# A second lead tile in the head, fewer half-exact tiles, and the value fold split between head and loop

## What was changed

- The first load brings tiles 0 and 1; both are normalised and transposed ahead of group 0's other three tiles. Tile 1's first key half stands directly behind tile 0's.
- wv is loaded right behind context groups 0 and 1; its first half is folded in the head, between tiles 1 and 2, its second half in tile 16. The bridge of four warming products, and three more behind tile 1, go.
- Group 1 is normalised half by GpSimd and half by ScalarE, and split in GpSimd's head. Tiles 3 and 4 become split tiles.
- The exact half remains only in tiles 38 and 42 (and from 46 on); tiles 6, 10, ... 34 are split whole.
- GpSimd's dequantising and decay work goes behind its last kn_lo. The query path starts five tiles earlier, or four.
- The tail gets one more warming product in four places.

```diff
-X_AT, Q_AT, QT_AT, V_AT = 6, 12, 16, 20
+X_AT, Q_AT, QT_AT, V_AT = 1, 8, 12, 16
...
-BRIDGE = 4
...
-FIRST_SPLIT = 1 + GROUP
+FIRST_SPLIT = 3
+HALF_FROM = TILES - 13
...
-            return (group_of(s) % RING, place_of(s)) if s else (LEAD, 0)
+            return (group_of(s) % RING, place_of(s)) if s > 1 else (LEAD, s)
...
-            return (group_of(s) % 2, place_of(s))
+            return (group_of(s) % 2, place_of(s)) if s > 1 else (2, s)
...
-            return 0 if place_of(s) != 1 and s <= WHOLE_UNTIL else HALF
+            return HALF if s > WHOLE_UNTIL or (place_of(s) == 1 and s >= HALF_FROM) else 0
...
+        def z_split_count(group):
+
+            return 1 if group == 1 else 2 if group == 0 else group + 1
...
         def _(sp):
             sp.dma_start(cst_col[:, :], cols_consts).then_inc(in_small, 16)
-            sp.dma_start(ctx_s[:, LEAD, 0:1, :], ctx_v[:, 0:1, :]).then_inc(ctx_in[LEAD], 16)
-            for g in range(2):
-                sp.dma_start(ctx_s[:, g, :, :], ctx_v[:, 1 + GROUP * g:1 + GROUP * (g + 1), :]).then_inc(ctx_in[g], 16)
+            sp.dma_start(ctx_s[:, LEAD, 0:2, :], ctx_v[:, 0:2, :]).then_inc(ctx_in[LEAD], 16)
+            sp.dma_start(ctx_s[:, 0, 1:GROUP, :], ctx_v[:, 2:1 + GROUP, :]).then_inc(ctx_in[0], 16)
+            sp.dma_start(ctx_s[:, 1, :, :], ctx_v[:, 1 + GROUP:1 + 2 * GROUP, :]).then_inc(ctx_in[1], 16)
+            sp.dma_start(wv_s[:, :], wv).then_inc(in_wv, 16)
             sp.wait_ge(ctx_in[0], 16)
             sp.wait_ge(ctx_in[1], 16)
-            sp.dma_start(wq_s[:, :], wq).then_inc(in_wq, 16)
-            sp.dma_start(w1_s[:, :], w1).then_inc(in_pool_w, 16)
-            sp.dma_start(fc1_q[:, :], fc1).then_inc(in_pool_w, 16)
-            sp.dma_start(fc2_q[:, :, :], fc2.rearrange("(c p) n -> p c n", c=MC)).then_inc(in_pool_w, 16)
...
             load(2)
+            sp.dma_start(wq_s[:, :], wq).then_inc(in_wq, 16)
             sp.dma_start(sel[:, :], chunk_select).then_inc(in_tail_w, 16)
             sp.dma_start(biasT[:, :], bias_rows).then_inc(in_bias, 16)
-            sp.dma_start(wv_s[:, :], wv).then_inc(in_wv, 16)
             sp.dma_start(wo_s[:, :, :], wo.rearrange("(c p) n -> p c n", c=PAIRS)).then_inc(in_tail_w, 16)
             sp.dma_start(w2_s[:, :, :], w2.rearrange("(c p) n -> p c n", c=MC)).then_inc(in_tail_w, 16)
             for n, w in enumerate((wqT, wkT, wvT, woT)):
                 sp.dma_start(attn_w[:, n, :], w).then_inc(in_tail_w, 16)
+            sp.dma_start(w1_s[:, :], w1).then_inc(in_pool_w, 16)
+            sp.dma_start(fc1_q[:, :], fc1).then_inc(in_pool_w, 16)
+            sp.dma_start(fc2_q[:, :, :], fc2.rearrange("(c p) n -> p c n", c=MC)).then_inc(in_pool_w, 16)
+            sp.dma_start(row[:, :], rows.partition_broadcast(P)).then_inc(in_row, 16)
...
-            first_z(LEAD, range(1), -1)
-            first_z(0, range(GROUP), 0)
-            pool.dma_start(row[:, :], rows.partition_broadcast(P)).then_inc(in_row, 16)
-            pool.wait_ge(one_zero_ready, 2)
...
+            first_z(LEAD, range(2), -1)
+            pool.wait_ge(one_zero_ready, 2)
+            z_shift(0, first=1)
+            first_z(0, range(1, GROUP), 0)
+            z_shift(1)
+            first_z(1, range(2), 1)
+            z_split(1)
+            z_split(0, first=FIRST_SPLIT - 1)
...
-            early_weights = {1: (0,), 2: (1,), 3: (2, 3), 4: (4,), 5: (5,), 6: (6,), 7: (7,)}
-            for s in range(1, TILES):
+            for s in range(2, TILES):
                 group, place = group_of(s), place_of(s)
-                if s == 1:
-                    z_shift(1)
-                    weight_extra(0)
-                    continue
+                if place == 2 and 0 < group < GROUPS - 2:
+                    z_shift(group + 2)
+                if s == X_AT + 3:
+                    pool.wait_ge(x_stat, 3)
+                    nc.gpsimd.tensor_scalar(xq[:, :], xs[:, :], x_mv[:, 0:1], x_r[:, 1:2],
+                                            ALU.subtract, ALU.mult).then_inc(xq_ready, 1)
...
                 if is_split(s - 1):
                     kn_low(s - 1)
-                if s == 2 or (place == 0 and 0 < group < GROUPS - 1):
+                if place == 0 and 0 < group < GROUPS - 1:
                     z_split(group + 1)
-                for j in early_weights.get(s, ()):
-                    weight_extra(j)
                 if s >= LATE:
                     residual_extra(s - LATE)
+            for j in (4, 5, 6, 7, 0, 1, 2, 3):
+                weight_extra(j)
...
-                elif s in (V_AT, V_AT + GROUP):
-                    half = (s - V_AT) // GROUP
+                elif s in (1, V_AT):
+                    half = min(s - 1, 1)
...
-            group_std(LEAD, 1, -1)
-            for half in range(2):
+            def weight_high(half):
                 act.wait_ge(wkf_ready, half + 1)
-                nc.scalar.activation(wk_hi[:, half * HALF:(half + 1) * HALF], k_ps[0][:, half, :],
+                nc.scalar.activation(wk_hi[:, half * HALF:(half + 1) * HALF], k_ps[1][:, half, :],
                                      ACT.Copy).then_inc(wk_hi_ready, 1)
-                if half == 0:
-                    group_std(0, GROUP, 0)
...
+            group_std(LEAD, -1, end=2)
+            weight_high(0)
             zT_high(2, 1, end=1)
-            zT_high(0, 2, end=1, bank=7)
-            square(0, 0)
+            group_std(0, 0, first=1)
+            weight_high(1)
+            zT_high(2, 2, first=1, end=2, bank=7)
+            square_half(0, 0, 0)
+            square_half(0, 0, 1)
+            norm(0, 0, 0)
             zT_high(0, 3, first=1)
-            norm(0, 0, 0)
             norm(0, 0, 1)
             act.wait_ge(z_ready, 1 + GROUP)
...
                 if s == 1:
-                    group_std(1, GROUP, 1)
+                    group_std(1, 1)
+                if s == 3:
+                    group_std(2, 2)
...
-                if group == 0 and place < 2:
-                    make_z(1, range(2 * place, 2 * place + 2))
+                if s == 1:
+                    make_z(1, range(2, GROUP))
...
-            def rstd(slot, count, group):
+            def rstd(slot, group, first=0, end=GROUP):
 
                 dve.wait_ge(std_ready, group + 2)
-                nc.vector.reciprocal(ln_r[:, slot, 0:count], ln_std[:, slot, 0:count]).then_inc(r_ready, 1)
...
+                nc.vector.reciprocal(ln_r[:, slot, first:end], ln_std[:, slot, first:end]).then_inc(r_ready, 1)
+
+            def lead_scalars():
+
+                dve.wait_ge(r_ready, 1)
+                nc.vector.tensor_tensor(ln_mr[:, LEAD, 0:2], mv[:, LEAD, 0:2, 0], ln_r[:, LEAD, 0:2],
                                         ALU.mult).then_inc(mr_ready, 1)
-                if between:
-                    between()
-                dve.wait_ge(mr_ready, group + 2)
-                nc.vector.tensor_scalar(ln_c[:, slot, 0:count], ln_mr[:, slot, 0:count], -1.0, 1.0,
+                dve.wait_ge(mr_ready, 1)
+                nc.vector.tensor_scalar(ln_c[:, LEAD, 0:2], ln_mr[:, LEAD, 0:2], -1.0, 1.0,
                                         ALU.mult, ALU.add).then_inc(zc_ready, 1)
...
+            dve.wait_ge(ctx_in[LEAD], 16)
+            stats(LEAD, range(2))
+            dve.wait_ge(bn_ready, 2)
+            aggregate(LEAD, range(2))
             nc.vector.tensor_copy(ident_r[:, :], ident).then_inc(ident_ready, 1)
-            dve.wait_ge(ctx_in[LEAD], 16)
-            stats(LEAD, range(1))
-            dve.wait_ge(bn_ready, 1)
-            aggregate(LEAD, range(1))
+            rstd(LEAD, -1, end=2)
+            lead_scalars()
             dve.wait_ge(ctx_in[0], 16)
-            stats(0, range(0, 2))
-            rstd(LEAD, 1, -1)
-            stats(0, range(2, 3))
-            z_scalars(LEAD, 1, -1, between=lambda: stats(0, range(3, GROUP)))
+            stats(0, range(1, GROUP))
             dve.wait_ge(bn_ready, 1 + GROUP)
-            aggregate(0, range(GROUP))
+            aggregate(0, range(1, GROUP))
...
                 dve.wait_ge(wk_hi_ready, half + 1)
-                nc.vector.tensor_tensor(wk_lo[:, half * HALF:(half + 1) * HALF], k_ps[0][:, half, :],
+                nc.vector.tensor_tensor(wk_lo[:, half * HALF:(half + 1) * HALF], k_ps[1][:, half, :],
...
             weight_low(0)
-            rstd(0, GROUP, 0)
-            z_scalars(0, GROUP, 0)
+            rstd(0, 0, first=1)
             zT_low(2, 1, end=1)
             weight_low(1)
-            zT_low(0, 2, end=1, bank=7)
+            zT_low(2, 2, first=1, end=2, bank=7)
             dve.wait_ge(ctx_in[1], 16)
             stats(1, range(0, 2))
             head_sums(0, 0, 0, 0)
+            stats(1, range(2, GROUP))
             head_sums(0, 0, 0, 1)
+            inverse(0, 0, 0)
+            normalise(0, 0, 0, 0)
             zT_low(0, 3, first=1)
-            inverse(0, 0, 0)
             inverse(0, 0, 1)
-            normalise(0, 0, 0, 0)
             normalise(0, 0, 0, 1)
```

(162 more changed lines are left out.)

8 lines of the change are left out of this document (1 added, 7 removed).

## The computation

```python
# x: (1, 64, 128) queries; ctx: (1, 6272, 128) context; 16 heads of 64; all float32
Kn = Vn = layernorm(ctx) * ln1_g + ln1_b;  Qn = layernorm(layernorm(x)) * ln1_g + ln1_b
q, k, v = heads(Qn @ wq), heads(Kn @ wk), heads(Vn @ wv)
out = (l2norm(q) @ l2norm(k).T) @ v          # no softmax: = qn @ (kn.T @ v)
x1 = ... + out @ wo + bo; then gelu MLP (w1, w2); 
x2 = x1 + retention attention(layernorm(x1)) # 16 heads of 8, decay, causal
x3 = x2 + 0.5 * silu MLP(layernorm(x2))      # int32 weights dequantised with scales
```

## The kernel as it stood

| | |
|---|---|
| measured time, median of 3 | 193.63 us |
| the profiled execution: its time, its span | 194.71 us, 192.8 us |
| PE / DVE / ACT / POOL busy | 183.8 / 163.8 / 149.4 / 126.6 us |
| PE idle ahead of the transposes of group 1 (L918, 21.67 us), released by POOL z_lo | 1.58 us |
| granted TensorE clock, 20 to 24 us; 24 to 28 us; 28 to 170 us | 0.89; 0.68; 1.00 |
| granted TensorE clock, 176 to 178 us; 178 to 180 us | 0.69; 0.50 |
| last normalising of tile 0 ends (L707) | 13.6 us |
| one key product in the loop (PE, step from one to the next) | 0.23 us |
| POOL per group beside kn_lo: z_hi, z_lo, ln_mr and ln_c | 0.62, 1.30, 0.20 and 0.20 us |

### Profiler output for the unedited kernel

One profiled execution on the slowest core, in us unless ns is written; L12 is line 12 of the kernel. 1 busy time (PEld: TensorE's weight loads), 2 busy tenths in 40 slices (PEclk: granted clock), 3 DMA queues, 4 the chain that ended last, 5 costly groups with the idle time before them and its releaser, 6 DMA issues.

```text
span 192.8 us, 2988 instructions
## 1 busy us (share of the span) xinstructions
PE 183.8 (95%) x862; PEld 131.6 (68%) x862; DVE 163.8 (85%) x460; ACT 149.4 (77%) x384; POOL 126.6 (66%) x129
## 2 busy tenths in 40 slices
PE   7999699989999999999999999999999999998884
PEld 2555455758767787687777887778777787585443
DVE  2799869999999999899899999999999999632461
ACT  3466658889899898998999989999899798227131
POOL 1322924997959779869698897988979989200000
PEclk9999979999999999999999999999999999998899
DMA  6599401001001001010020100000000000000000
GB/s 184 186 367 344 124 3 56 0 0 54 2 0 54 5 2 54 0 54 3 0 54 0 23 35 3 0 0 0 0 3 0 3 0 0 0 3 0 0 0 10
DMA packets 5905, 7.85 MB, mean 41 GB/s; under 512 B 497, under 2 KB 3449, under 8 KB 5889
## 3 DMA queue, kind: packets, MB, share of 16 engines
q1 hardware_dynamic: 5376, 6.26, 10.7%
q0 software_dynamic: 144, 0.85, 1.2%
q10 hardware_dynamic: 368, 0.56, 0.9%
HBM read 7.63 MB, written 0.03 MB: 40 GB/s over the span
## 4 chain that ended last, share of the span: by engine, by line
PE 73%; DVE 14%; ACT 4%; POOL 3%; DMA 2%; issue 2%; SPq 0%; POOLq 0%; ACTq 0%; DVEq 0%
PE ps L946 10%; PE ps L948 9%; PE ps L947 9%; PE ps L983 7%; PE ps L975 7%; PE ps L974 7%; PE ps L970 5%; PE ps L959 4%; PE ps L918 4%; DVE n L691 4%; DVE kn L707 3%; DMA ctx_s<-in_ctx 2%; PE ps L989 2%; DVE bn L657 1%; POOL z_lo L398 1%
## 5 line engine op out<-in xcount | busy, mean ns | idle before, releaser
L406 POOL TENSOR_TENSOR kn_lo<-kn,kn_hi 128x1024 fp32r<-128x1024 f32 (+1 forms) x43 | 90.0, 2097 | 16.4 <-ACT kn_hi L514 16.4
L691 DVE TENSOR_REDUCE n<-k_sq 128x8 f32<-128x512 f32 x98 | 63.3, 680 | 5.5 <-ACT k_sq L530 4.6
L707 DVE SCALAR_TENSOR_TENSOR kn<-rinv,ps 128x512 f32<-128x512 f32 x98 | 66.3, 677 | 1.6
L530 ACT ACTIVATE k_sq<-ps 128x512 f32<-128x512 f32 x98 | 54.6, 593 | 3.8 <-PE ps L948 2.3
L514 ACT ACTIVATE kn_hi<-kn 128x512 fp32r<-128x512 f32 x74 | 46.4, 633 | 1.2
L946 PE MATMUL ps<-wk_lo,zT_hi 128*128 128x512 f32 x96 | 41.7, 434 | 0.4 <-DVE kn L707 0.3
L948 PE MATMUL ps<-wk_hi,zT_hi 128*128 128x512 f32 x96 | 38.2, 398 | 0.0
L947 PE MATMUL ps<-wk_hi,zT_lo 128*128 128x512 f32 x96 | 38.1, 397 | 0.0
L974 PE MATMUL ps<-kn_hi,z_lo 128*128 128x512 f32 x74 | 33.8, 457 | 0.0
L975 PE MATMUL ps<-kn_hi,z_hi 128*128 128x512 f32 x74 | 29.2, 394 | 0.0
L535 ACT ACTIVATE nrm<-n 128x8 f32<-128x8 f32 x98 | 20.5, 209 | 9.9 <-DVE n L691 9.8
(11 more groups left out here) (163 smaller groups left out, 194.8 us busy)
## 6 DMA issues: line engine op xcount, KB each, us to landing
ctx_s<-in_ctx SPq DMA_DIRECT2D x12, 256.0 KB, 2.8
row<-in_rows POOLq DMA_DIRECT2D x1, 832.0 KB, 8.0
wk_s<-in_wk ACTq DMA_DIRECT2D x2, 256.0 KB, 3.7
wq_s<-in_wq SPq DMA_DIRECT2D x1, 512.0 KB, 3.7
w_s<-in_w SPq DMA_DIRECT2D x2, 256.0 KB, 4.0
fc_q<-in_fc SPq DMA_DIRECT2D x2, 256.0 KB, 4.9
wv_s<-in_wv SPq DMA_DIRECT2D x1, 512.0 KB, 5.7
wo_s<-in_wo SPq DMA_DIRECT2D x1, 512.0 KB
```

The lines of the kernel that those rows point to most:

```text
L406: nc.gpsimd.tensor_tensor(kn_lo[:, buf, at:INNER], kn[:, buf, at:INNER], kn_hi[:, buf, at:INNER].bitcast(F32), ALU.subtract).then_inc(kn_l ...
L530: nc.scalar.activation(k_sq[:, buf, half * HALF:(half + 1) * HALF], k_ps[buf][:, half, :], ACT.Square).then_inc(sq_ready, 1)
L691: nc.vector.tensor_reduce(n2[:, buf, half * HH:(half + 1) * HH], heads(k_sq[:, sq, :])[:, half * HH:(half + 1) * HH, :], AX_X, ALU.add).th ...
L707: nc.vector.scalar_tensor_tensor(heads(kn[:, buf, :])[:, h, :], rinv[:, buf, h].unsqueeze(2).broadcast_to([P, HH, XD]), 1.0 / TINY, k_ps[k ...
```

## Measured

Change in run time: -3.3%.

The changed kernel took 187.24 us (median of 4, 187.18 to 187.51), the one before 194.44 us (192.49 to 197.81) beside it: ratio 0.967, 95% interval 0.958 to 0.975. The profiled execution took 187.18 us with a span of 185.1 us.

The account below looks back on a forecast made before the run. The prediction took TensorE to bound the loop, busy 60.00 of 60 us. Its sum was 193.6 - 4.0 (head) - 0.6 (loop) - 0.4 (tail) = 188.6, put at 189.0 us for DMA and new waits, range 186.8 to 191.8.

Parts of the forecast that it names:

- The head: Before the loop: group 1 split earlier, VectorE then sets the pace, tile 6 starts at some 26.3 us, about 4.0 us sooner.
- should therefore reach the end: TensorE time removed, or a TensorE stall closed ahead of the loop, was claimed to shorten the whole kernel.
- The loop: Fully split tiles save TensorE 0.16 us in eight tiles, 0.3 for tile 4; only 0.6 us counted because of GpSimd's load.
- The tail: First MLP's products at half clock: half of the possible saving, 0.7 us, less 0.3 for added warming products; 0.4 us counted.
- a single base of 193.6 us: Whole kernel: the old kernel's time from which the forecast subtracted its gains.
- The allowance of 0.4 us for the DMA of wv and new waits: Head: some gain lost to wv's load beside the context groups and the new order's waits, moving 188.6 to 189.0 us.

## Afterwards

### Why the prediction was right, and what it missed

The measured time was 187.24 us against 194.44 (ratio 0.967); 189.0 was forecast, in a range of 186.8 to 191.8.

**Main cause.** The old kernel let TensorE, which fills the loop, run dry twice early in it (1.58 us for the split of context group 1, 0.88 us for xq, the normalised query), and the 1.2 GHz level followed the first gap for 3.4 us; the changed kernel closes both, and moves TensorE work out of the loop. With only two things of the change in the old kernel (group 1 normalised half by GpSimd and split early; xq on GpSimd and not on VectorE, and transposed a tile later) the time was 191.47 us against 195.01, ratio 0.983 (0.975 to 0.991): about half of the gain, and at full clock 190.8 against 192.7, about a third. The first alone gave 0.995 (0.989 to 1.002), since the second place then took most of it back. Undoing parts of the changed kernel one at a time: normalising group 1 late again costs 2.3 us, which is part of that half; a fold product in the loop and not in the head's gap 0.9 us; half-exact tiles from tile 6 on 0.9 us. The remainder, some 2 us, was not taken apart further than the tail below. Between the two profiled executions the lead was 4.5 us at tile 14 and 6.6 us at tile 48, and the tail made 1.2 us more.

**Clock.** Of the 7.2 us some 2 us is clock. The old kernel took 192.4 to 192.9 us in the five of its 40 executions that had full clock, and 194.7 in the median; the changed one always had full clock. At full clock the times are 192.7 and 187.2 us, so 5.4 us is order and work. The half clock behind the 1.58 us wait is thus usual and not certain: in those five executions there was none.

**The head: right, for a reason that held.** I said that the old head stops TensorE for the split of group 1 (1.58 us) and then runs it at half clock, and that in the new order VectorE would set the pace, with tile 4 normalised and tile 6 started at 26.3 us, some 4.0 us sooner. VectorE worked almost without a gap and ended tile 4 at 26.31; the keys of tile 6, which need its first half only, started at 25.85, against 29.91 by the same view of before: 4.06 us sooner. The early split alone brought 3.4 of these. With warming products in that same gap the clock stayed full, and from group 1's transposes to tile 7's keys it took 9.71 us and not 11.35: the drop is a loss of its own, 1.6 us, beside the wait. The Trainium skill, "TensorE: Matmul & The Clock Gate", section "What's actually happening", says that TensorE's clock follows how busy it has been of late, 1.2 GHz after idling and 2.4 GHz after sustained work; by that rule a gap can cost more than its length. The traces agree there, with 2.17 us idle and then 3.4 us at half speed. (The four rows of 2.76 us that I called four exact products are two, of two rows each; the comparison with 1.72 us stands.)

**The step that failed: the head's gain "should therefore reach the end".** In the old loop it would not have. VectorE's xq, 64x128 elements, took 1.41 us in the trace of before and 1.62 us with the early split, each time until GpSimd's 2.4 us kn_lo beside it had ended. TensorE ran dry behind it, 0.9 and 2.2 us. With the early split, 2.7 of the 3.4 us were gone by tile 14. On VectorE at the changed kernel's early place, where GpSimd ran nothing, xq took 0.34 us, and the kernel 187.29 us, no more than with xq on GpSimd. The change happened to move xq off VectorE and to tile 4, and I did not price that part at all, though the wait stood in the trace. The hold of xq is as by the rule of the Trainium skill, "SBUF — State Buffer", section "Who interferes with whom", that a VectorE tensor_scalar in a two-port mode and a GpSimd instruction exclude each other for the whole length of the one that began first; the three durations agree with it. That xq ran in such a mode no profile row shows. That the head's gain held in the changed kernel (4.5 us at tile 14) is luck as far as my reasoning goes.

**The loop: counted 0.6 us, and too little.** I held the whole splitting down because GpSimd would need 11.9 us a group against TensorE's 11.8. With one half exact again in eight tiles the changed kernel took 0.9 us more, and GpSimd was seldom the limit: from 50 to 100 us it was busy 47.42 us, and TensorE still 49.61. I also left out that half the fold of wv goes from the loop into a gap of the head: 0.9 us, measured. GpSimd did bite once, ahead of tile 16, where TensorE waited 0.4 us for the split of group 4. At tile 8 the lead on the old kernel fell from 4.05 to 3.15 us, but half of that is two products more, 0.47 us, that the split of tile 4 puts there; the rest is short waits, the largest 0.3 us ahead of the transposes of group 2.

**The tail: counted 0.4 us, too little.** Between the two profiled executions it is 1.2 us shorter. The added warming products cost nothing (187.12 and 187.25 us without them at full clock), where I charged 0.3; without them two of four executions lost 1.5 and 2.6 us. So the gain forecast, 4.6 us, is 2.6 us short of the measured 7.2: the head was right, and the loop and the tail were counted too low, against a single base of 193.6 us for an unsteady kernel (194.44 beside the changed one).

**The allowance of 0.4 us for the DMA of wv and new waits** was not seen: tile 2 started at 12.88 us against 13.16, with wv loaded beside the context groups.

The parts need not add, since closing one wait lengthened another in the old kernel. Not run alone: the split of tiles 3 and 4 (by the durations of its products 0.3 us each), and the new order of the two lead tiles.

### What to carry to other kernels

When a wait at the front of a chain is closed, ask what the next one will be at the new time: list every wait of the bounding engine in the stretch behind it, however short, and look at what the releasing engine was held by. A gap of TensorE can cost its own length and the half clock behind it. Independent work put into it can save either: half a fold in a gap of the head saved its own 0.9 us, and seven warming products in the 1.58 us gap kept the clock. Judge a kernel with unsteady clock by its executions at full clock first, and by its spread second.

### What the runs showed of the hardware that was not expected

- One VectorE instruction of 64x128 float32 took 0.34 us alone, and 1.41, 1.62, 1.63 and 1.65 us with a GpSimd subtraction of 128x1024 beside it, each time ending within 0.1 us of that one's end. The same operation took 0.80 us on GpSimd.
- The same program on the same inputs took from 192.41 to 197.22 us, for the most part by granted clock (1.00 to 0.966), though executions with the same mean clock of 0.982 still lay 1.9 us apart. The five kernels with the added warming products in the tail (the changed one, and it with xq on VectorE, with half-exact tiles, with the fold in the loop, and with group 1 normalised late) stayed within 0.3 us of their median; the last did so with a 2.0 us gap of TensorE and a mean clock of 0.991 in each of its four executions.
- TensorE idle for 1.42 us (the wait for kn_hi, in the old kernel with the early split and xq transposed later) was followed by the 1.2 GHz level, but 1.37 us (the wait for xq, in the old kernel with warming products in its first wait) and 1.0 us (for the split of group 3, in the old kernel with the early split and xq on GpSimd, and for zT_lo in the changed one with the fold in the loop) were not, in the profiled executions.
